# Graph propagations by matrix products: two float16 parts of 48 columns instead of three bfloat16 parts

**Profile.** The page is one execution under the profiler, slowest core; times in us unless marked ns, Lnnn a source line. Parts: engine busy times, 40 slices in busy tenths (PEclk is TensorE's granted clock), DMA queues, the critical chain, the costliest instruction groups (busy, mean ns, idle before and its releaser), DMA issues.

```text
span 2753.9 us, 69116 instructions
## 1 busy us (share of the span) xinstructions
PE 2269.0 (82%) x18953; PEld 1563.8 (57%) x18954; DVE 1883.9 (68%) x6605; ACT 1014.4 (37%) x2847; POOL 1539.3 (56%) x1633
## 2 busy tenths in 40 slices
PE   2998899867788677674999998888888888888886
PEld 1444489655666455443999998544444444444443
DVE  7999975458877777777766667655555555555555
ACT  2557760125555444442000000444444444444443
POOL 5027777746666777772000000577777777777774
PEclk9999989868877667776999999799999999999998
DMA  1000000123333333332000000333333333333332
GB/s 40 2 10 1 1 3 3 44 74 80 79 80 82 81 85 85 88 84 49 2 3 3 3 3 7 51 53 53 51 53 53 53 52 52 53 52 53 51 53 35
DMA packets 258665, 121.35 MB, mean 44 GB/s; under 512 B 155416, under 2 KB 257352, under 8 KB 258480
## 3 DMA queue, kind: packets, MB, share of 16 engines
q1 hardware_dynamic: 208064, 86.41, 13.3%
q0 software_dynamic: 50416, 32.47, 9.4%
HBM read 110.68 MB, written 8.05 MB: 43 GB/s over the span
## 4 chain that ended last, share of the span: by engine, by line
POOL 20%; PE 16%; issue 14%; DVE 2%; POOLq 0%; ACT 0%; DMA 0%; DVEq 0%; ACTq 0%
POOL adj L677 20%; PE psum L830 12%; PE psum L825 2%; PE psum L1000 1%; PE psum L1022 0%; PE psum L1032 0%; PE psum L1038 0%; PE psum L1025 0%; POOLq L670 0%; PE psum L1016 0%; DMA adj<-node_table,adj 0%; PE psum L848 0%; DVE scr L1852 0%; ACT scr L1229 0%; DVE adj L1905 0%
## 5 line engine op out<-in xcount | busy, mean ns | idle before, releaser
L677 POOL DMA_INDIRECT adj<-node_table,adj x784 | 742.7, 947 | 716.3 <-issue 701.6
L651 POOL DMA_INDIRECT scr<-msg_table,scr x504 | 478.9, 950 | 219.0 <-issue 150.9
L830 PE MATMUL psum<-scr,adj 128*128 128x144 bf16 x6600 | 414.5, 226 | 0.0
L830 PEld LDWEIGHTS psum<-scr,adj 128*128 128x128 f16 x6600 | 412.9, 98 | 0.0
L923 PE MATMUL psum<-scr 125*128 125x192 f32 x672 | 225.7, 456 | 161.5 <-DVE scr L1678 94.3
L1924 DVE CAST adj<-psum 128x192 bf16<-128x192 f32 x196 | 70.1, 358 | 294.8 <-PE psum L1038 294.8
L633 POOL DMA_INDIRECT rec_table<-rel_b,idx_msg x168 | 166.2, 989 | 181.7 <-DVE idx_msg L1450 128.1
L923 PEld LDWEIGHTS psum<-scr 125*128 125x128 f32 x672 | 139.3, 249 | 212.2 <-issue 205.4
L1285 ACT ACTIVATE adj<-psum,adj 128x512 f32<-128x512 f32 x196 | 134.7, 687 | 252.7 <-PE psum L1032 204.2
L1130 ACT ACTIVATE adj<-psum 128x250 f32 (+1 forms) x392 | 181.2, 486 | 118.0 <-PE psum L775 113.6
L1022 PE MATMUL psum<-adj 64*128 64x512 f32 x392 | 221.3, 645 | 0.8 <-ACT adj L1272 0.8
(11 more groups left out here) (362 smaller groups left out, 3906.4 us busy)
## 6 DMA issues: line engine op xcount, KB each, us to landing
scr<-msg_table SPq DMA_DIRECT2D x336, 93.8 KB
adj<-rel_rows SPq DMA_DIRECT2D x196, 128.0 KB
adj<-node_table,adj POOLq DMA_INDIRECT x784
scr<-src_rows SPq DMA_DIRECT2D x84, 128.0 KB
scr<-msg_table,scr POOLq DMA_INDIRECT x504
adj<-in_edge_attr_dram SPq DMA_DIRECT2D x390, 16.0 KB
msg_table<-scr SPq DMA_DIRECT2D x25, 192.0 KB, 2.0
rec_table<-rel_b,idx_msg POOLq DMA_INDIRECT x168
```

Of the source, the lines that this page charges most:

```text
L651: pool.indirect_dma_start(out=GM[:, k % 3, t * D:(t + 1) * D], out_offset=None, in_=msg_table, in_offset=bass.IndirectOffsetOnAxis(ap=IDX[ ...
L677: pool.indirect_dma_start(out=G3[:, k, t, 0:D], out_offset=None, in_=node_table, in_offset=bass.IndirectOffsetOnAxis(ap=IDX3[:, k, t:t + 1 ...
L830: last = nc.tensor.matmul(psum[:, 3 + (b - 1) % 5, (m - m0) * PART:(m - m0 + 1) * PART], lhsT=adj_blk[:, q, m, :], rhs=parts[:, q, :, :], ...
```

**Timings so far.**

| what | value |
|---|---|
| time, median of 3 runs | 2762.18 us (2761.55 to 2763.73) |
| profiled execution: time, span | 2756.14 us, 2753.9 us |
| busy PE / PEld / DVE / ACT / POOL | 82% / 57% / 68% / 37% / 56% of the span |
| propagations of the first layer | about 418 to 498 us |
| propagations of the third layer | about 1306 to 1713 us |
| TensorE busy, 1383.7 to 1466.0 us (two propagations) | 79.94 us |
| VectorE busy, the same stretch | 53.97 us |
| granted TensorE clock, the same stretch | 0.98 |

**Reference program.**

```python
# first layer: twice
x = segment_sum(w[:, None] * x[c], r, num_segments=n)       # w = dinv[r] * dinv[c]

# third layer: K = 10 times
def prop(h):
    return segment_sum(enorm[:, None] * h[src], dst, num_segments=N)
outs = [x, c0 * x + c1 * prop(x)]
for n in range(2, K + 1):
    outs.append(bn * outs[-1] + cn * outs[-2] + an * prop(outs[-1]))
x3 = sum(coef[i] * outs[i] for i in range(K + 1))
```

**Modification.** The values become two float16 parts: the value rounded, and the remainder times 4096. A product has 96 columns. VectorE recombines with one multiplication by 1/4096 and one addition instead of a reduction over three parts, and makes the second part in one operation. In the third layer's loop the split is arranged anew: the second part is made from the value times 4096 (with a scale held in `st(8)`), and the update of `x3` comes after the parts are handed over.

```diff
+XPART = 2 * D
+LOW = 4096.0
-        XP = [scr[:, k * 1800:(k + 1) * 1800].bitcast(BF16).rearrange("p (q j f) -> p q j f", j=3, f=D) for k in range(2)]
+        XP = [scr[:, k * 1800:k * 1800 + NT * D].bitcast(F16).rearrange("p (q j f) -> p q j f", j=2, f=D) for k in range(2)]
@@ propagate
-                                    last = nc.tensor.matmul(psum[:, m, 0:PART], lhsT=adj_blk[:, q, m, :], rhs=parts[:, q, :, :],
+                                    last = nc.tensor.matmul(psum[:, m, 0:XPART], lhsT=adj_blk[:, q, m, :], rhs=parts[:, q, :, :],
                                                             start=(q == 0), stop=(q == NT - 1))
-                                last = nc.tensor.matmul(psum[:, 3 + (b - 1) % 5, (m - m0) * PART:(m - m0 + 1) * PART], lhsT=adj_blk[:, q, m, :],
+                                last = nc.tensor.matmul(psum[:, 3 + (b - 1) % 5, (m - m0) * XPART:(m - m0 + 1) * XPART], lhsT=adj_blk[:, q, m, :],
@@ VectorE
                 if b == 0:
-                    return psum[:, 0:TPB, 0:PART].rearrange("p m (c f) -> p m f c", c=3)
-                return psum[:, 3 + (b - 1) % 5, 0:(BANKS[b][1] - BANKS[b][0]) * PART].rearrange("p (m c f) -> p m f c", c=3, f=D)
+                    return psum[:, 0:TPB, 0:D], psum[:, 0:TPB, D:XPART]
+                both = psum[:, 3 + (b - 1) % 5, 0:(BANKS[b][1] - BANKS[b][0]) * XPART].rearrange("p (m c f) -> p m c f", c=2, f=D)
+                return both[:, :, 0, :], both[:, :, 1, :]
+
+            def sum_of(y, b, c):
+                high, low = bank_of(b)
+                c.do(vec.tensor_scalar(y, low, 1.0 / LOW, None, ALU.mult))
+                return vec.tensor_tensor(y, y, high, ALU.add)
 
             def split(parts, z, r, m0, m1):
                 X = parts[:, m0:m1, :, :]
                 V.do(vec.tensor_copy(X[:, :, 0, :], z))
                 V.do(vec.tensor_tensor(r, z, X[:, :, 0, :], ALU.subtract))
-                V.do(vec.tensor_copy(X[:, :, 1, :], r))
-                V.do(vec.tensor_tensor(X[:, :, 2, :], r, X[:, :, 1, :], ALU.subtract))
+                V.do(vec.tensor_scalar(X[:, :, 1, :], r, LOW, None, ALU.mult))
@@ first layer
-                    vec.tensor_reduce(y, bank_of(b), AX.X, ALU.add).then_inc(s_bank, 1)
+                    sum_of(y, b, V).then_inc(s_bank, 1)
@@ third layer
+            V.did(vec.tensor_scalar(st(8), dinv_in[:, :], LOW, None, ALU.mult))
-                        vec.tensor_reduce(y, bank_of(b), AX.X, ALU.add).then_inc(s_bank, 1)
+                        sum_of(y, b, L).then_inc(s_bank, 1)
                         dve.wait_ge(s_bank, i * (2 * NB) + ((2 + u) * NB + b + 1))
                         L.do(vec.tensor_tensor(y, y, bc(st(0)[:, m0:m1]), ALU.mult))
                         L.do(vec.scalar_tensor_tensor(pn, pn, rec[:, bass.ds(n + K, 1)], y, ALU.mult, ALU.add))
+                        X = XP[1 - u][:, m0:m1, :, :]
+                        L.did(vec.tensor_tensor(X[:, :, 0, :], pn, bc(dinv_in[:, m0:m1]), ALU.mult))
+                        L.do(vec.tensor_tensor(r, pn, bc(st(8)[:, m0:m1]), ALU.mult))
+                        L.do(vec.scalar_tensor_tensor(X[:, :, 1, :], X[:, :, 0, :], -LOW, r, ALU.mult, ALU.add))
+                        dve.sem_inc(s_xp, 1)
                         L.did(vec.scalar_tensor_tensor(x3[:, m0:m1, :], pn, small[:, bass.ds(n + 49, 1)], x3[:, m0:m1, :], ALU.mult, ALU.add))
-                        L.do(vec.tensor_tensor(y, pn, bc(dinv_in[:, m0:m1]), ALU.mult))
-                        X = XP[1 - u][:, m0:m1, :, :]
-                        L.do(vec.tensor_copy(X[:, :, 0, :], y))
-                        L.do(vec.tensor_tensor(r, y, X[:, :, 0, :], ALU.subtract))
-                        L.do(vec.tensor_copy(X[:, :, 1, :], r))
-                        L.do(vec.tensor_tensor(X[:, :, 2, :], r, X[:, :, 1, :], ALU.subtract))
-                        dve.sem_inc(s_xp, 1)
```

More of the change, by code:

```diff
@@ L1840, in _ @@
             L = Count(dve, v_l2)
-            PER = 2 * (1 + 8 * NB)
+            PER = 2 * (1 + 7 * NB)
             with dve.Fori(0, K // 2) as i:
@@ L1855, in _ @@
                         L.do(vec.scalar_tensor_tensor(pn, pn, rec[:, bass.ds(n + K, 1)], y, ALU.mult, ALU.add))
-                        L.did(vec.scalar_tensor_tensor(x3[:, m0:m1, :], pn, small[:, bass.ds(n + 49, 1)], x3[:, m0:m1, :], ALU.mult, ALU.add))
-                        L.do(vec.tensor_tensor(y, pn, bc(dinv_in[:, m0:m1]), ALU.mult))
-                        X = XP[1 - u][:, m0:m1, :, :]
-                        L.do(vec.tensor_copy(X[:, :, 0, :], y))
-                        L.do(vec.tensor_tensor(r, y, X[:, :, 0, :], ALU.subtract))
-                        L.do(vec.tensor_copy(X[:, :, 1, :], r))
-                        L.do(vec.tensor_tensor(X[:, :, 2, :], r, X[:, :, 1, :], ALU.subtract))
-                        dve.sem_inc(s_xp, 1)
+                        X = XP[1 - u][:, m0:m1, :, :]
[3 more added lines that the diff above has]
+                        dve.sem_inc(s_xp, 1)
+                        L.did(vec.scalar_tensor_tensor(x3[:, m0:m1, :], pn, small[:, bass.ds(n + 49, 1)], x3[:, m0:m1, :], ALU.mult, ALU.add))
                 assert L.n == PER
+            dve.wait_ge(v_l2, K // 2 * PER)
             layernorm(H3, LNT3)
```

**Estimate beforehand.** The prediction took TensorE to bound the third layer, with ten propagations on the path to the end. From 2762 us it took 125 for shorter products, added 3 for bank chains and took 2 for the first layer: 2638 us, range 2626 to 2660.

**Effect.** The kernel now needs 4.5% less time.

The kernel takes 2638.93 us (median of 4 runs, 2631.36 to 2640.57) against 2762.23 us: 123.3 us less, a ratio of 0.9548 with a 95% interval of 0.9529 to 0.9567. The profiled execution took 2639.82 us, with a span of 2637.7 us.

What follows compares the result with a forecast made beforehand.

Steps and rivals of the forecast that it cites:

- 122 us for the third layer: Third layer, ten propagations: 125 us saved by shorter products, less 3 us for the last banks' chains.
- A product would take 42.5 ns: Third layer, TensorE: 96 columns cut a product from 62.5 to 42.5 ns, saving 12.5 us a propagation, 125 in ten.
- pessimistic end: Third layer, TensorE: a straight line between 144-column and one-column products would give 51 ns a product.
- VectorE would keep up: Third layer, banks: VectorE falls from 3.46 to about 2.85 us a bank, staying just behind TensorE's 3.2 us.
- The rival that VectorE paces the banks: Third layer: VectorE stays at 3.46 us a bank; about 97 us gain remains, time near 2665 us; no separate chance.
- 0.3 us would show at each propagation's end: Third layer: the next propagation's first bank waits for the last bank's VectorE chain, 0.3 us a time, 3 in all.
- The first layer's 25 us: First layer, two propagations: they shrink 25 us, but work behind waits for GpSimd; at most 4 us count, 2 taken.
- the bound: Readback after the first layer: issued at 555.59 us, used from 559.78, so at most 4 us of saving come through.
- The strongest way to slower: Waits for VectorE between banks keep TensorE at its low clock: about 2930 us; chance of slower 0.02.
- The price of 85 ns a product: Low-clock case on TensorE: 85 ns a product adds 625 x 22 ns twelve times, about 2930 us.

**Why the prediction was right.**

The forecast was 2638 us, in a range of 2626 to 2660; measured were 2638.93 us. **The main cause is the shorter product on TensorE: 62.5 ns fell to 42.5 ns, 625 times in each of the ten propagations of the third layer, where nothing else runs.** With the product put back to 144 columns, by a third group of zeros and with all else of the change kept, the kernel took 2762.28 us, all that it took before (2763.02 beside it). With VectorE's old chain and products of 96 columns it took 2675.14 us.

That the forecast was met within 1 us is partly luck. It had 122 us for the third layer, 2 for the first and nothing for the rest; between the two traces the third layer gave 120.0 us, the stages up to it 4.0, and the last stage, which the change doesn't touch, took 7.9 back. The medians are 123.3 us apart, the traces 116.2.

Point by point:

- *A product would take 42.5 ns, in proportion to its columns with a small fixed part, and the weight loads would not bound it.* It took 42.53 ns (525 in 22.33 us of the chain of waits). The forecast took 62.5 ns at 144 columns and scaled it. Its pessimistic end, 51 ns, was a straight line to the row with one column (625 products in 17.0 us, 27 ns each). That line was the wrong model, since the row with one column sits on a floor: in a run that multiplied the first part alone, products of 48 columns at the full granted clock were spaced about 25.5 ns too. The 27 ns are besides a mean over two clocks: in the trace of the kernel before, 126 of these products took 3.29 us at a granted clock of 1.00, and 154 took 4.29 us at 0.50 (shown below); less the last product's own 0.165 us, that is 25 and 27 ns from one to the next. The Trainium skill, in "TensorE: Matmul & The Clock Gate", section "Back-to-back issue gap", gives columns / 2.4 + 2.5 ns for a lone product, 62.5 and 42.5 ns at 144 and 96 columns, and the trace agrees with both. The same section holds that in a stream of weight loads and products each product is spaced wider, 81 ns at 128 columns; here every product has its own weight load, and the trace shows 62.5 ns at 144 columns at the full clock, so the measurement decides against that figure.
- *VectorE would keep up, at 2.85 us a bank against 3.2 us.* It did: it still idles 0.37 us before a bank late in a propagation (0.46 us in the mean), and that wait ends with TensorE. The margin is thin. One more operation of 0.3 us a bank made the kernel 9 us slower, where a VectorE that set the pace would have cost 28. With the old chain, which takes 3.41 us a bank with its reduction cut to two parts, 36 us of the gain were lost. So the new chain is no cause by itself (with 144 columns it gained nothing), but it is a condition: without it, 96 columns give 88 us and not 123. The rival that VectorE paces the banks, at 3.46 us each, had been priced at 97 us of gain. Its price was too kind: it held the pace alone, and left out that TensorE then waits at the propagation's end (2.85 us in one case) and restarts at half its clock.
- *0.3 us would show at each propagation's end, 3 us in all.* Inside a round it was right: TensorE waits 0.36 us for the last parts. At the round's end it was low. TensorE's idle time before the first bank grew from 2.31 to 2.73 us at one round's end, a hole of 0.56 us opened inside that bank, and the bank still starts slowly: from the end of one round's last product to that of the next one's first bank 8.07 us pass, 4.88 more than 75 products need, where before it were 4.09 more. The other rounds' ends differ (of the four, the hole is in the first alone), but in the mean a round fell by 23.6 us, 1.3 us less than its products. The term was 6 to 7 us, not 3.

The products with one column, in the kernel before (start us, us, line, count; then the stretch with its clock):

```profile
393.86 3.29 PE L807 MATMUL psum<-onesh,adj 128*128 128x1 f16 x126
394.00:397.00 3.00, 3.00 (x126) 1.00 0.05 6
...
402.86 4.29 PE L807 MATMUL psum<-onesh,adj 128*128 128x1 f16 x154
403.00:407.00 4.00, 4.00 (x154) 0.50 0.03 5
```

The timeline of the kernel after shows both ends of propagations, L827 being the first bank's product (start us, us, engine, line, operands, count, idle before):

```profile
1328.88 0.30 PE L827 MATMUL psum<-scr,adj 128*128 128x96 f16 x3 [0.36 <-DVEq L1868]
...
1355.28 2.45 PE L827 MATMUL psum<-scr,adj 128*128 128x96 f16 x39 [2.73 <-issue]
...
1358.29 2.33 PE L827 MATMUL psum<-scr,adj 128*128 128x96 f16 x36 [0.56 <-issue]
```

- *The first layer's 25 us would be hidden behind GpSimd, with at most 4 us, say 2, coming through.* The mechanism held. The propagations ended 24.5 us earlier, and VectorE then waited 20.80 us for the readback of GpSimd's scatter. The size was low. From the first layer norm to the one before the third layer, three traces with 144 columns in the first layer take 894.8, 897.9 and 897.5 us, and four with fewer 888.6 to 892.0 us, 6 us less in the mean; putting the old first layer back cost 7 us by the medians, inside the spread of its runs. The step that failed is the bound: the 4.2 us between issuing the readback and using it were read from one trace, and in the two other traces with 144 columns in the first layer that distance is 6.6 and 11.5 us. With fewer columns it is 2.2 to 2.3 us in all four traces, where VectorE waits for the readback to land; so what could come through was about 2, 4 and 9 us.
- *The strongest way to slower was that waits between banks keep TensorE at its low clock.* With the change it did not come: after the first bank of the third layer the slow start after a round's end is there as before, and only there. The mechanism is real, though. With the old chain and 96 columns TensorE waited for VectorE inside rounds too, and the mean granted clock of the third layer's propagations was 0.93, not 0.98. The price of 85 ns a product was near: at half speed products of 96 columns were spaced about 80 ns in that run. Stretches of 0.8 us of the kernel after, at a round's end (busy us and count of products, granted clock, DMA share, GB/s), show half of full speed, 1.2 GHz, from soon after TensorE's idle time and its restart, and full speed again some 3 us on:

```profile
1355.00:1355.80 0.80, 0.52 (x13) 1.00 0.09 20
...
1356.60:1357.40 0.80, 0.80 (x14) 0.50 0.00 0
...
1359.80:1360.60 0.80, 0.80 (x24) 1.00 0.09 20
```

- *What stays open.* The stage after the third layer was 7.9 us longer in the trace of after than in that of before, with the same code. The traces show where: 4.9 us of it lie behind GpSimd's last gather, which is followed by 35.5 us where it was 30.6, at a granted clock of 0.55 where it was 0.70. The two other long traces of that stage have 0.55 there too, and the three other short ones 0.73 to 0.78. So the time goes with TensorE's clock. It also comes and goes within one kernel: of the four runs of after, the one of 2631.36 us had a granted clock of 0.902, the three of 2638.04 to 2640.57 us 0.897. Whether the change has a part in it was not tried. The cause of the idle time at a round's end and of the 0.56 us hole wasn't tried either; the DMA queues show three transfers of instructions (0.05 MB) between 1350 and 1362 us, so the loading of code is a candidate.

The stretch from GpSimd's last gather to the end, before and after (busy us and count of products, granted clock, DMA share, GB/s):

```profile
2723.30:2753.90 30.60, 13.62 (x66) 0.70 0.18 28
...
2602.20:2637.70 35.50, 18.80 (x66) 0.55 0.15 25
```

**What to carry to other kernels.**

A chain of short products with a weight load each can be priced from its own trace: take the rate at the present number of columns, scale it, and use the product with one column only as a floor, not as the other end of a line. Look up the granted clock of each row first: a mean over two clocks is the rate of neither. Then price the engine that empties the banks at the new rate: here VectorE's slack of 1.2 us a bank fell to 0.4, and without its own shortening a third of the gain would have been lost. Columns beyond that are worth much less: at 48 columns VectorE sets the pace, and 41.5 us came of the 97 that were expected if TensorE alone had set it.

A saving in a stage that another engine's work overlaps counts only down to the end of that work; read the slack from more than one trace before giving it as a bound.

**What the runs showed of the hardware that I had not expected.**

Products with a weight load of 128x128 each, in a stream and at the full granted clock, were spaced 62.5 ns at 144 columns, 42.53 ns at 96, and 25 to 25.5 ns both at 48 and at one: in step with the columns down to 96, and at 48 and below a floor. The step from 96 to 144 columns is 20.0 ns, 0.416 ns a column; carried on it would give 22.5 ns at 48, so there the floor costs about 3 ns. At half the clock products of 96 columns were spaced about 80 ns and those of one column 27 ns, so the lower clock all but doubles the price of a product of 96 columns and hardly touches that of one column. Float16 and bfloat16 values against float16 weights took the same time to the hundredth of a microsecond (34.38 us for 550).
